# Third layer's attention: transposed unnormalised probabilities kept per image, one value product per image, row sums divided out in its eviction

## The diff under test

Probabilities are no longer divided by their row sums before they are transposed. The transposed, unnormalised probabilities of a whole image are kept in SBUF, in two buffers, and the value product is made once per image: 256 queries wide over four column groups, its two halves in consecutive steps. The reciprocals of the row sums are spread by GpSimd to 128x128 per token tile (each head's over its 16 channels), transposed by TensorE beside the product, evicted by ScalarE, and multiplied in by VectorE as it evicts the product. The tile's later steps come four steps later, and the loop drains over 11 steps instead of 7. Some semaphores are shared with later stages and their counts shifted.

```diff
@@ -250,14 +251,16 @@
         vp2 = take([P, 2, 2, H2 // 2, 96])
         mx2 = take([P, 2, 4])
         p2 = take([P, 2, 4, HW])
-        pT2 = take([P, 2, 8, P])
+        pT2 = take([P, 2, 2, H2, HW])
         sm2 = take([P, 2, 4])
-        rc2 = take([P, 2, 4])
-        oT2 = take([P, P])
+        rc2 = take([P, 4, H2])
+        rx2 = take([P, 4, H2, D2])
+        rT2 = take([P, HW])
+        oT2 = take([P, HW])
         gsc, gbi = gsum[:, 2, :], gsum[:, 3, :]
         ln = {n: sem("ln_" + n) for n in ("tr", "t", "st", "mv", "ve", "sd", "r", "rs", "a", "ta", "aT", "aTs", "gpe")}
         l2 = {n: sem("l2_" + n) for n in (
-            "h", "qk", "q", "k", "qm", "v", "vs", "sc", "mx", "exp", "rc", "norm", "pT", "pTs", "pTd", "pv", "oTs",
+            "h", "qk", "q", "k", "qm", "v", "vs", "sc", "mx", "exp", "rc", "norm", "rx", "pT", "pTs", "pTd", "pv", "rTs", "oTs",
             "proj", "t2")}
 
 
@@ -362,6 +365,11 @@
         token_d = nc.dram_tensor("token_d", [P * K3, 1], F32).ap()
 
         block = ctx.enter_context(nc.Block())
+
+        def by_key(pc, pair):
+
+            q, h = pc // 2 % 2 * P, 4 * (pc % 2) + 2 * pair
+            return pT2[:, pc // 4, :, h:h + 2, q:q + P].rearrange("p t h q -> p h t q")
 
         def mixed(kt, pc):
 
@@ -537,15 +545,18 @@
                     pool.tensor_tensor(rrs[:, u:u + 1], rve[:, u:u + 1], minus_half, ALU.pow).then_inc(rn["rs"], 1)
 
 
-            def l2_step(cur, prev, prev2, prev3, prev4, prev5):
-                row_rs(0, row_tile(prev5))
-                if prev is not None:
-                    m, u = 8 * prev[0] + prev[1], prev[1] % 2
-                    pool.wait_ge(l2["rc"], m + 1)
-                    pool.tensor_tensor(p2[:, u, :, :], p2[:, u, :, :], rc2[:, u, :].unsqueeze(2).broadcast_to([P, 4, HW]),
-                                       ALU.mult).then_inc(l2["norm"], 1)
-
-            by_chunks(pool, 5, l2_step)
+            def l2_step(*at):
+                row_rs(0, row_tile(at[9]))
+                tile = row_tile(at[1])
+                if tile is not None:
+                    r, u = tile[0], at[1][1] // 2
+                    pool.wait_ge(l2["rc"], 2 * r + 2)
+                    if not (isinstance(at[1][0], int) and r < 4):
+                        pool.wait_ge(l2["pv"], 2 * at[1][0] + at[1][1] // 4 - 1)
+                    pool.tensor_tensor(rx2[:, u, :, :], cst("ones").rearrange("p (h d) -> p h d", d=D2),
+                                       rc2[:, u, :].unsqueeze(2).broadcast_to([P, H2, D2]), ALU.mult).then_inc(l2["rx"], 1)
+
+            by_chunks(pool, 9, l2_step)
             stage_end(pool, 3)
 
             pool.wait_ge(zeroed, 32)
@@ -815,19 +826,25 @@
             def l2_v(b, u):
                 act.wait_ge(l2["v"], b + 1)
                 if not isinstance(b, int) or b >= 2:
-                    act.wait_ge(l2["pv"], 4 * b - 4)
+                    act.wait_ge(l2["pv"], b - 1)
                 act.activation(vp2[:, u, :, :, :].rearrange("p t a (h x) -> p (t a h) x", x=48)[:, :, 0:D2],
                                ps[:, 7, 0:HW].rearrange("p (x d) -> p x d", d=D2), ACT.Copy).then_inc(l2["vs"], 1)
 
-            def l2_step(cur, prev, prev2, prev3, prev4, prev5, prev6, prev7):
-                row_aT(0, row_tile(prev7))
+            def l2_step(*at):
+                cur, prev2 = at[0], at[2]
+                row_aT(0, row_tile(at[11]))
+                if at[4] is not None and at[4][1] % 4 == 3:
+                    act.wait_ge(l2["pv"], 2 * at[4][0] + at[4][1] // 4 + 1)
+                    act.wait_ge(l2["oTs"], 2 * at[4][0] + at[4][1] // 4)
+                    act.activation(rT2[:, :], ps[:, 6, HW:512], ACT.Copy).then_inc(l2["rTs"], 1)
                 if prev2 is not None:
                     pk, pc = prev2
-                    i = 8 * pk + pc
+                    i, b = 8 * pk + pc, 2 * pk + pc // 4
                     act.wait_ge(l2["pT"], 8 * i + 4)
-                    if prev4 is not None:
-                        act.wait_ge(l2["pv"], i - 1)
-                    act.activation(pT2[:, pc % 2, 0:4, :].rearrange("p t q -> p (t q)"), ps[:, 4, :], ACT.Copy).then_inc(l2["pTs"], 1)
+                    if pc % 4 == 0 and not first(b, 2):
+                        act.wait_ge(l2["pv"], b - 1)
+                    act.activation(by_key(pc, 0), ps[:, 4, :].rearrange("p (h t q) -> p h t q", h=2, t=2),
+                                   ACT.Copy).then_inc(l2["pTs"], 1)
                 if cur is not None:
                     k, s = cur
                     m, u, b = 8 * k + s, s % 2, 2 * k + s // 4
@@ -1195,17 +1212,21 @@
                                           ALU.max).then_inc(rn["lgs"], 1)
 
 
-            def l2_step(cur, prev, prev2, prev3, prev4, prev5, prev6, prev7):
-                odd4 = prev4 is not None and prev4[1] % 2 == 1
-                if odd4:
-                    r = 4 * prev4[0] + prev4[1] // 2
-                    dve.wait_ge(l2["pv"], 2 * r + 2)
-                    dve.wait_ge(l2["proj"], r)
-                    dve.tensor_copy(oT2[:, :], ps[:, 6, 0:P]).then_inc(l2["oTs"], 1)
+            def l2_step(*at):
+                cur, prev, prev2 = at[:3]
+                tile8 = row_tile(at[8])
+                if tile8 is not None and tile8[1] == 0:
+                    b = 2 * at[8][0] + at[8][1] // 4
+                    dve.wait_ge(l2["pv"], b + 1)
+                    dve.wait_ge(l2["rTs"], b + 1)
+                    dve.wait_ge(l2["proj"], tile8[0])
+                    dve.tensor_tensor(oT2[:, :], ps[:, 6, 0:HW], rT2[:, :], ALU.mult).then_inc(l2["oTs"], 1)
                 if prev is not None:
                     m, u = 8 * prev[0] + prev[1], prev[1] % 2
                     dve.wait_ge(l2["exp"], 4 * m + 4)
-                    dve.reciprocal(rc2[:, u, :], sm2[:, u, :]).then_inc(l2["rc"], 1)
+                    if not first(m, 8):
+                        dve.wait_ge(l2["rx"], 4 * prev[0] + prev[1] // 2 - 3)
+                    dve.reciprocal(rc2[:, prev[1] // 2, 4 * u:4 * u + 4], sm2[:, u, :]).then_inc(l2["rc"], 1)
                 if cur is not None:
                     k, s = cur
                     m, u, b = 8 * k + s, s % 2, 2 * k + s // 4
@@ -1215,25 +1236,26 @@
                     dve.wait_ge(l2["sc"], m + 1)
                     dve.tensor_reduce(mx2[:, u, :], ps[:, 2 * u:2 * u + 2, :].rearrange("p a (h k) -> p (a h) k", k=HW), AX.X,
                                       ALU.max, negate=True).then_inc(l2["mx"], 1)
-                row_logits(0, row_tile(prev7))
+                row_logits(0, row_tile(at[11]))
                 if prev2 is not None:
                     pk, pc = prev2
-                    i = 8 * pk + pc
+                    i, b2 = 8 * pk + pc, 2 * pk + pc // 4
                     dve.wait_ge(l2["pT"], 8 * i + 8)
-                    if prev4 is not None:
-                        dve.wait_ge(l2["pv"], i - 1)
-                    dve.tensor_copy(pT2[:, pc % 2, 4:8, :].rearrange("p t q -> p (t q)"), ps[:, 5, :]).then_inc(l2["pTd"], 1)
-                if odd4:
+                    if pc % 4 == 0 and not first(b2, 2):
+                        dve.wait_ge(l2["pv"], b2 - 1)
+                    dve.tensor_copy(by_key(pc, 1), ps[:, 5, :].rearrange("p (h t q) -> p h t q", h=2, t=2)).then_inc(l2["pTd"], 1)
+                if tile8 is not None:
+                    r = tile8[0]
                     dve.wait_ge(l2["proj"], r + 1)
                     if first(r, 1):
                         dve.wait_ge(ln["ta"], 8)
-                    row_sum(0, (r, prev4[1] // 2 % 2), ps[:, 7, 0:C], a0, l2["t2"])
-                row_norm(0, row_tile(prev5))
+                    row_sum(0, tile8, ps[:, 7, 0:C], a0, l2["t2"])
+                row_norm(0, row_tile(at[9]))
                 if cur is not None and s % 4 == 3 and (not isinstance(b, int) or b + 2 < B):
                     l2_h(b + 2, s // 4)
 
             dve.wait_ge(rt["loads"], 176)
-            by_chunks(dve, 7, l2_step)
+            by_chunks(dve, 11, l2_step)
             stage_end(dve, 3)
 
 
@@ -1679,8 +1701,28 @@
                     ins = pe.matmul(ps[:, 7, t * P:t * P + P], hq2[:, u, t * P:t * P + P], mat("v2"), start=True, stop=True)
                 ins.then_inc(l2["v"], 1)
 
-            def l2_step(cur, prev, prev2, prev3, prev4, prev5, prev6, prev7):
-                tile7 = row_tile(prev7)
+            def l2_pv(b, bu, x):
+
+                if x == 0:
+                    pe.wait_ge(l2["vs"], b + 1)
+                    pe.wait_ge(l2["pTs"], 4 * b + 4)
+                    pe.wait_ge(l2["pTd"], 4 * b + 4)
+                    if not first(b, 1):
+                        pe.wait_ge(l2["oTs"], b)
+                for kt in range(2):
+                    for g in range(4):
+                        ins = pe.matmul(ps[32 * g:32 * g + 32, 6, 0:HW], vp2[:, bu, kt, g, 32 * x:32 * x + 32],
+                                        pT2[:, bu, kt, 2 * g + x, :], start=(x == 0 and kt == 0), stop=(x == 1 and kt == 1))
```

(82 more changed lines are left out.)

## The computation

```python
def _L2_attn_ref(x, gn_scale, gn_bias, w_qkv, b_qkv, w_proj, b_proj):
    # B, N, C = 16, 256, 128; NUM_HEADS = 8; d = 16
    ...
    qkv = h @ w_qkv + b_qkv
    qkv = qkv.reshape(B, N, H, 3, d)
    q, k, v = (qkv[..., 0, :], qkv[..., 1, :], qkv[..., 2, :])
    scores = jnp.einsum('bnhd,bmhd->bhnm', q, k) * (1.0 / np.sqrt(d)).astype(x.dtype)
    attn = jax.nn.softmax(scores, axis=-1)
    vals = jnp.einsum('bhnm,bmhd->bnhd', attn, v).reshape(B, N, C)
    out = vals @ w_proj + b_proj
    return out + x
```

## Where the time went without the edit

| | before |
|---|---|
| median of 3 runs (lowest to highest) | 1219.08 us (1217.78 to 1219.88) |
| the profiled execution's own time | 1224.54 us |
| its span in the trace | 1222.7 us |
| TensorE busy (matmul) | 896.5 us, 73% |
| TensorE weight load busy | 708.0 us, 58% |
| VectorE busy | 798.6 us, 65% |
| ScalarE busy | 635.5 us, 52% |
| GpSimd busy | 587.1 us, 48% |
| value products of the third layer, first and last start | 319.0 and 575.2 us |

### One profiled run, no edit

How to read it: one execution, slowest core, us unless ns; L and a number is a source line. 1 busy time by engine, 2 the same in 40 slices (tenths; PEclk the granted TensorE clock), 3 DMA queues, 4 the chain that set the end, 5 groups by cost and what they waited for, 6 DMA issues and landing times. The chain is left out here.

```text
span 1222.7 us, 24048 instructions
## 1 busy us (share of the span) xinstructions
PE 896.5 (73%) x7886; PEld 708.0 (58%) x7886; DVE 798.6 (65%) x1837; ACT 635.5 (52%) x1922; POOL 587.1 (48%) x494
## 2 busy tenths in 40 slices
PE   4787868975999999998004663399999999997107
PEld 2555556854777777776002543378787878785106
DVE  6999964667688778886860000656676767665666
ACT  4899974565676666675001220655555555553101
POOL 4788861216455544554004886555555555552010
PEclk9899998995799999999555786599999999998558
DMA  8600000000000000000401334400000000000202
GB/s 266 156 0 0 0 2 1 0 1 1 1 2 1 0 0 0 0 1 10 129 5 50 58 54 58 109 1 1 2 1 0 0 0 0 0 2 1 69 2 74
DMA packets 44509, 32.28 MB, mean 26 GB/s; under 512 B 3102, under 2 KB 41278, under 8 KB 44454
## 3 DMA queue, kind: packets, MB, share of 16 engines
q1 hardware_dynamic: 38567, 27.13, 7.8%
q0 software_dynamic: 5888, 4.46, 2.7%
HBM read 18.57 MB, written 12.88 MB: 26 GB/s over the span
## 5 line engine op out<-in xcount | busy, mean ns | idle before, releaser
L545 POOL TENSOR_TENSOR arena<-arena 128x1024 f32<-128x1024 f32 x64 | 121.2, 1893 | 63.3 <-DVE arena L1208 62.7
L838 ACT ACTIVATE arena<-ps,arena 128x256 f32<-128x256 f32 x256 | 117.9, 473 | 48.2 <-DVE arena L1216 44.7
L916 ACT ACTIVATE arena<-ps,arena 128x256 f32<-128x256 f32 x256 | 117.9, 473 | 29.2 <-DVE arena L1402 15.0
L1880 PEld LDWEIGHTS ps<-arena 128*128 128x128 f32 x1024 | 120.7, 192 | 14.5 <-issue 11.5
L1880 PE MATMUL ps<-arena 128*128 128x128 f32 x1024 | 127.9, 278 | 0.1
L537 POOL TENSOR_TENSOR rrs<-rve,work 128x1 f32<-128x1 f32 x64 | 35.2, 550 | 182.4 <-DVE rve L1171 182.4
L1855 PE MATMUL ps<-arena,wdn 128*128 128x256 f32 x512 | 121.2, 380 | 1.2 <-ACT arena L916 1.2
L1855 PEld LDWEIGHTS ps<-arena,wdn 128*128 128x128 f32 x512 | 93.6, 190 | 12.2 <-issue 1.4
L614 POOL TENSOR_TENSOR arena<-wpost,arena 128x512 f32<-128x512 f32 x64 | 66.5, 1040 | 56.0 <-DVE arena L1394 55.9
L1402 DVE TENSOR_REDUCE arena<-ps 128x4 f32<-128x1024 f32 x64 | 77.7, 1214 | 16.2 <-PE ps L1855 16.2
L907 ACT ACTIVATE wdn<-ps 128x512 f32<-128x512 f32 x64 | 38.3, 598 | 89.7 <-PE ps L1880 89.6
(11 more groups left out here) (292 smaller groups left out, 2263.4 us busy)
## 6 DMA issues: line engine op xcount, KB each, us to landing
rows_d<-big SPq DMA_DIRECT2D x2, 2048.0 KB, 8.7
big<-sums_d SPq DMA_DIRECT2D x8, 512.0 KB, 7.2
big<-in_x SPq DMA_DIRECT2D x4, 512.0 KB, 9.1
sums_d<-wdn SPq DMA_DIRECT2D x1, 2048.0 KB, 10.7
sums_d<-tt SPq DMA_DIRECT2D x1, 2048.0 KB, 15.6
out<-wdn SPq DMA_DIRECT2D x8, 256.0 KB, 2.1
arena<-in_wup SPq DMA_DIRECT2D x8, 170.5 KB, 2.4
wdn<-in_wdn SPq DMA_DIRECT2D x1, 1360.0 KB
```

Of the source, the lines that this page charges most:

```text
L545: pool.tensor_tensor(p2[:, u, :, :], p2[:, u, :, :], rc2[:, u, :].unsqueeze(2).broadcast_to([P, 4, HW]), ALU.mult).then_inc(l2["norm"], 1)
L838: act.activation(p2[:, u, h, :], ps[:, 2 * u + h // 2, (h % 2) * HW:(h % 2 + 1) * HW], ACT.Exp, bias=mx2[:, u, h:h + 1], accum_out=sm2[:, ...
L916: act.activation(p3[:, u, h, :], ps[:, 2 * u + h // 2, (h % 2) * HW:(h % 2 + 1) * HW], ACT.Exp, bias=mx3[:, u, h:h + 1], accum_out=sm3[:, ...
L1880: pe.matmul(ps[:, 4 + kt, t * P:(t + 1) * P], p3[:, pc % 2, t, kt * P:kt * P + P], mix3[:, pc % 2, t, :], start=True, stop=True).then_inc( ...
```

## Timing with the edit

Run time went up by 0.65%.

| | before | after |
|---|---|---|
| median, us (lowest to highest) | 1218.43 (1217.22 to 1219.88), 4 runs | 1227.73 (1225.93 to 1229.74), 4 runs |
| ratio to before | | 1.0065 (95%: 1.0044 to 1.0086) |
| the profiled execution's own time | 1224.54 | 1229.74 |
| its span in the trace | 1222.7 | 1227.7 |

What follows compares the result with a forecast made beforehand. TensorE was taken to bound the token attention: 31.8 us less work on it, minus 1 us for other engines' holds and 4 us at the stage's end, gives 27 us less, 1192 us (1183 to 1206 in 8 cases of 10).

Steps and rivals of the forecast that it cites:

- TensorE sets the pace: Token attention, about 318 to 580 us: TensorE, busy 37.4 of 40 us, bounds; net 31.8 us less work on it.
- The product itself: Value products of the token attention: 70.9 us of TensorE become 34.3 us as in the later attention stage, 36.6 us less.
- The added transposes: 32 transposes of the reciprocals added on TensorE, 0.15 us each, 4.8 us in all.
- 1 us covers the steps in which other engines hold TensorE: Token attention loop: 1 us given back for steps in which ScalarE or VectorE holds TensorE.
- VectorE's mask gets shorter without GpSimd's division: Mask of 128x256, 1042 ns beside the division, shortens; VectorE falls from 3.4 to about 3.1 us a chunk.
- the end of the stage gets 4 us longer: Last transposes to last router logits, now 9.5 us: 4 us more, with a whole image's product and two token tiles there.
- The route to a slower end: ScalarE waits for the product before evicting reciprocals, ahead of its exponentials: 2.5 us on each of 16 images, 1231 us; slower 0.04.

## Afterwards

### Why the prediction was wrong

**The main cause of the measured outcome.** The kernel became slower, and not a little faster, because TensorE's granted clock now fell from 2.4 to 1.2 GHz in the middle of the loop. Before the change every step had a piece of the value product just ahead of the point at which TensorE waits for VectorE's router logits. After it the product stands in two steps of four, and in the first of the other two TensorE waits there up to 1.1 us. Four images saw a fall. Three of them took 21.1 instead of 15.5 us and one 18.5 instead of 15.8, 3 x 5.6 + 2.7 = 19.5 us, where the kernel before lost about 3 us in two images. In the three slow images the clock fell just as this wait ended. In the fourth, the first of the loop, it fell at a wait of 1.70 us for VectorE's eviction. With one unread matmul an image put into the pause the three images went back to 15.5 us, and the kernel took 1214.09 us instead of 1227.73, faster than before (0.9957, 0.9941 to 0.9974). Images that had no fall kept their time (47.14 us for three, against 47.10), so the matmul works by the clock and not by another order of waits. The Trainium skill, "TensorE: Matmul & The Clock Gate", section "A second HAM failure mode: psum-queue depth-cycling", says of another kernel, in bf16, that TensorE "micro-idles between MM groups frequently enough that HAM oscillates" (HAM is the gate of TensorE's clock). The traces here show the same kind of thing, with waits of mostly 1.1 us and less between matmuls and images of 21.1 us.

The falls are not the larger part of the miss. The forecast was 1192 us. With the clock kept up the kernel took 1214, still 22 us more; the falls added the other 14 (18.5 us of the loop, of which the kernel with the unread matmul loses some again in later stages). The 22 us come mostly from the step that follows.

**That TensorE sets the pace, so that 31.8 us less work are 31.8 us less time.** This is the step that failed. At full clock TensorE was busy 94.7% of the time before (46.98 of 49.59 us), which seemed to say so. The product itself was sized well: with the clock up it takes 34.3 us, as forecast, in place of 70.9. The added transposes took 7 us, not 4.8. In three images at full clock TensorE's busy time fell by 4.8 us (46.98 to 42.20), 25 in sixteen. But an image went only from 16.5 to 15.7 us, 0.8 us or 13 us in 16 images. Even that is not the product's: leaving GpSimd's division out of the kernel before, with the old product in place, brought an image to 15.5 us, with TensorE busy in 46.55 of 46.55 us. That kernel's loop took 238.8 us, against 259.7 before and 241.7 for the whole change with the unread matmul. The 5% that TensorE idled before were thus GpSimd's doing, which the prediction had kept off its sum; by which path GpSimd held TensorE is not shown. Once this is gone a second bound stands almost at the same height, so that less work on TensorE becomes idle time on TensorE. Such idle time is where the clock fell.

**That the clock stays as it is.** The prediction has no term for the clock; it took 1.00 for granted over the whole loop. The mean granted clock of the loop went from 0.96 to 0.88, and was 0.98 with the unread matmul.

**That 1 us covers the steps in which other engines hold TensorE.** Mis-sized. At full clock it idles 4.90 us in three images after the change, against 49.59 - 46.98 = 2.61 before: some 12 us over 16 images more, not 1. The largest wait is for the logits, 9.0 us in the 200 us from 340 to 540, a wait that the trace before does not list there.

**That VectorE's mask gets shorter without GpSimd's division.** Right: 1042 to 419 ns, and 419 also with the division left out of the kernel before, where nothing else in this loop was changed. VectorE's busy time in three images fell from 40.53 to 36.77 us. The Trainium skill, "SBUF — State Buffer", section "Who interferes with whom", states that VectorE and GpSimd share a pair of SBUF ports that `tensor_scalar` can take in its fast modes, and that the one who comes second blocks; this pair of numbers agrees, though no run shows the ports themselves.

**That the end of the stage gets 4 us longer.** Right in kind, forecast too small: from the last row maxima to the last logits 14.8 us became 21.0, 6.2 more.

**The route to a slower end**, that ScalarE waits for the product ahead of its exponentials in 16 images. The wait is there, about 1.25 us once an image, but it is slack. With it taken away from the kernel that has the unread matmul, the time was 1214.13 us against 1214.09, and an image took 15.7 us either way. The kernel did end slower, but by a route that the prediction did not name, the clock.

**The sum as it came out in the profiled pair.** The loop begins 1.8 us earlier and takes 260.3 us instead of 259.7. Without the falls it would take some 18 us less (241.7 with the unread matmul), and the falls give these back. The end of the stage adds 6 us, and -1.8 + 0.6 + 6.2 = 5.0 us is the difference of the two spans. The rest of the kernel runs as before.

**What stays open.** What holds an image at 15.5 to 15.7 us once the clock is up was not isolated. It is not ScalarE's wait for the product. It is not the reciprocal's place in the chain of maxima and exponentials either: with the unread matmul in place and the reciprocal put behind the maxima three images still took 46.65 us instead of 47.14, though the first two images gained 4 us and the kernel took 1207.97 us. What is left, and only argued, is the PSUM bank through which q and k, values, projections, token transposes and logits take turns, each handed on by VectorE or ScalarE in its fixed order. Nor is it known what, beside the pause, decides whether the clock falls. The pause comes in nearly every image and a fall only in about one of four. With the product made 128 columns wide again (52.2 us of TensorE for the stage instead of 34.3) the same wait of 9.1 us remained and TensorE's busy share was nearly the same (90.2% against 89.6%), but the time at 1.2 GHz in the loop went from 51 to 17 us. The product once per image with GpSimd's division kept was not run, so what it is worth by itself is open too.

### What to carry to other kernels

Before taking work from the engine that looks like the bound, ask what made it idle in the stretch: leaving out the other suspect alone (here GpSimd's division) shows whether the work or that suspect is worth the time, and where the next bound lies. On TensorE a saving that turns into a pause can cost more than it saved, since the granted clock may fall (here the falls cost the loop 18.5 us, and it had gained 18); read the clock per image beside the time per image, not the mean of a page. Where a pause can't be removed, a small unread matmul in it is a cheap test of whether the clock is the cause.

### What the runs showed of the hardware

With TensorE busy 42.20 of 47.10 us between the falls and no wait longer than 1.1 us, the granted clock still fell to 1.2 GHz in three images, for 13.7 us each, and each of these falls cost an image 5.6 us. One added matmul of 0.60 us an image kept the clock at 2.4 GHz there, although a wait of up to 0.7 us remained. A `tensor_scalar` of 128x256 on VectorE took 1042 ns beside GpSimd's 128x1024 multiplications and 419 ns without them. The products of 128 columns took 70.9 us over the stage when issued chunk by chunk, and 52.2 us when those of an image were issued in two consecutive steps; why was not tested.
